# Two attentions whose stacks of Q and K are loaded by the batch in place of by the group of four heads

### Which function is being tuned?

```python
attn = jnp.einsum('bqhd,bkhd->bhqk', q, k) / scale      # scale = 4
mask = jnp.tril(jnp.ones((t, t), dtype=jnp.bool_))      # causal one only
attn = jnp.where(mask[None, None, :, :], attn, -1000000000.0)
attn = jax.nn.softmax(attn, axis=-1)
out = jnp.einsum('bhqk,bkhd->bqhd', attn, v).reshape(b, t, c)
```

### What does the change do?

From batch 2 on, the stacks of a batch come in twelve transfers of 256 KB, all 16 heads at once, issued in the first step of the batch before it, once the batch before that is done with its values. Before, the stacks of batch b + 2 were loaded in the steps of batch b and the first of b + 1, a group at a time. One semaphore for each buffer counts them, and TensorE waits for it once a batch, before the first scores by queries of that batch (two groups ahead). The loads of batches 0 and 1 stay as they were. The order of SyncE in the step of group 0 is: maxima, stacks, store of `att`.

```diff
+        def load_stacks(engine, b, p):
+
+            for dst, first, which in ((qs[p], 0, Q_PARTS), (ks[p], CB, K_PARTS)):
+                for n, part in enumerate(which):
+                    src = k.parts_dram[b, part, first:first + CB].rearrange("n p t -> (n p) t")
+                    engine.dma_start(dst[n * HD:(n + 1) * HD], src.rearrange("(h e) t -> e h t", e=HD)
+                                     ).then_inc(stack_loaded[p][0], 16)
...
-                before, _, of, group = moved(b, i, p, g, -1)
-                if isinstance(before, int) and not 0 <= before < B - 2:
-                    pass
-                else:
-                    sp.wait_ge(pv_done, U * before + J * (group + 1))
-                    load_group(before + 2, of, group)
+                if g == 0 and not (isinstance(b, int) and not 1 <= b < B - 1):
+                    sp.wait_ge(pv_done, U * b)
+                    load_stacks(sp, b + 1, 1 - p)
...
-                if n == 0:
+                if n == 0 and (g1 == 0 or isinstance(i1, int) and i1 == 0):
                     pe.wait_ge(stack_loaded[p1][g1], 16 * LOADS * (i1 + 1))
```

### What did one profiled run look like?

One profiled execution on the slowest core, in us unless ns is written; L12 is line 12 of the kernel. 1 busy time (PEld: TensorE's weight loads), 2 busy tenths in 40 slices (PEclk: granted clock), 3 DMA queues, 4 the chain that ended last, 5 costly groups with the idle time before them and its releaser, 6 DMA issues. The chain is left out here.

```text
span 3516.0 us, 59702 instructions
## 1 busy us (share of the span) xinstructions
PE 3217.7 (92%) x17236; PEld 1883.3 (54%) x17237; DVE 2323.5 (66%) x5671; ACT 1628.9 (46%) x2471; POOL 1465.6 (42%) x1848
## 2 busy tenths in 40 slices
PE   7999997998977999998799699999999874999998
PEld 3666664675653444444566333333333363788887
DVE  4656563676866888886466499999999577222222
ACT  2323322553543666666244267767767531233332
POOL 1545444445764444443366511111111066455554
PEclk8999998999997999999799799999999997999999
DMA  2000000002446434341356643333333263444442
GB/s 92 25 22 22 15 16 12 9 12 82 150 161 125 127 113 125 113 126 48 121 202 207 171 137 111 104 110 112 109 115 99 67 208 120 168 147 137 141 146 75
DMA packets 275180, 369.23 MB, mean 105 GB/s; under 512 B 46722, under 2 KB 232178, under 8 KB 275058
## 3 DMA queue, kind: packets, MB, share of 16 engines
q1 hardware_dynamic: 253042, 314.17, 27.7%
q0 software_dynamic: 18176, 50.49, 5.3%
q10 hardware_dynamic: 3840, 3.15, 0.7%
HBM read 249.17 MB, written 128.18 MB: 107 GB/s over the span
## 5 line engine op out<-in xcount | busy, mean ns | idle before, releaser
L1317 DVE TENSOR_REDUCE full_mx<-full_psS 128x1 f32<-128x512 f32 x1024 | 659.7, 687 | 76.0 <-PE full_psS L1170 73.3
L1259 ACT ACTIVATE full_pT<-full_psT 128x1024 f32<-128x1024 f32 x512 | 496.3, 1021 | 215.6 <-PE full_psT L1191 209.7
L1259 ACT ACTIVATE causal_pT<-causal_psT 128x1024 f32<-128x1024 f32 (+3 forms) x512 | 338.7, 710 | 216.3 <-PE causal_psT L1191 215.9
L1170 PE MATMUL full_psS<-full_ks,full_qs 96*128 96x512 bf16 x1024 | 356.5, 390 | 20.9 <-DMA full_ks<-parts_dram 19.0
L1384 POOL TENSOR_SCALAR_AFFINE_SELECT causal_pT<-causal_pT 128x256 f32<-128x256 f32 x512 | 205.0, 406 | 348.7 <-ACT causal_pT L1259 343.0
L1366 POOL DMA_DIRECT2D residual_dram<-x_res x64 | 36.2, 566 | 653.1 <-DMA full_qs<-full_mrow 653.1
L1191 PE MATMUL full_psT<-full_qs,full_ks 98*128 98x512 bf16 x1024 | 306.1, 380 | 0.3
L1317 DVE TENSOR_REDUCE causal_mx<-causal_psS 128x1 f32<-128x384 f32 (+1 forms) x512 | 301.1, 618 | 5.9 <-PE causal_psS L1174 3.3
L1170 PE MATMUL causal_psS<-causal_ks,causal_qs 96*128 96x128 bf16 (+3 forms) x1024 | 273.5, 310 | 22.4 <-DMA causal_ks<-parts_dram 19.4
L1170 PEld LDWEIGHTS full_psS<-full_ks,full_qs 96*128 96x128 bf16 x1024 | 98.7, 97 | 335.1 <-DVE full_mx L1317 221.9
L1202 PE MATMUL full_psO<-full_pT,full_vp 128*32 128x512 f32 x2048 | 272.8, 604 | 0.9 <-ACT full_pT L1259 0.6
(11 more groups left out here) (271 smaller groups left out, 5922.6 us busy)
## 6 DMA issues: line engine op xcount, KB each, us to landing
exp_w<-in_moe_W SPq DMA_DIRECT2D x35, 1024.0 KB, 7.1
parts_dram<-rot_parts SPq DMA_DIRECT2D x16, 1536.0 KB, 6.0
causal_qs<-parts_dram SPq DMA_DIRECT2D x384, 64.0 KB, 2.2
parts_dram<-mid_parts SPq DMA_DIRECT2D x16, 1536.0 KB, 6.0
full_qs<-parts_dram SPq DMA_DIRECT2D x384, 64.0 KB, 2.3
causal_ks<-parts_dram SPq DMA_DIRECT2D x360, 64.0 KB, 2.2
full_ks<-parts_dram SPq DMA_DIRECT2D x360, 64.0 KB, 2.7
exp_rt<-rows_dram SPq DMA_DIRECT2D x35, 260.0 KB, 3.0
```

Source lines behind the costliest of these rows:

```text
L1170: last = nc.tensor.matmul(psS[:, m, 0:seen(qt)], qs[p1][0:KS, h, qt * P:(qt + 1) * P], ks[p1][0:KS, h, 0:seen(qt)], start=True, stop=not b ...
L1259: nc.scalar.activation(pT[:, u % 2, 2 * pr:2 * pr + 2, first_q(u):T], psT[:, pr, :, first_q(u):T], ACT.Exp, scale=HD ** -0.5).then_inc(exp ...
L1317: nc.vector.reduce_max(out, scores, axis=AX.X).then_inc(max_done, 1)
```

### How fast was the old version?

| What | Value |
|---|---|
| time, median of 3 runs | 3517.14 us |
| the profiled execution's own time | 3517.9 us |
| its span in the trace | 3516.0 us |
| TensorE busy, whole span | 3217.7 us (92%) |
| VectorE / ScalarE busy, whole span | 2323.5 us (66%) / 1628.9 us (46%) |
| TensorE busy in the causal attention, 1400 to 1500 us | 99.94 of 100 us, granted clock 1.00 |
| TensorE busy in the full attention, 2600 to 2700 us | 99.97 of 100 us, granted clock 1.00 |
| VectorE busy in these two stretches | 90.01 us, 92.05 us |
| maxima of two groups in turn issued, causal | at 1500.63 and 1509.51 us: one group every 8.9 us |
| a 64 KB transfer of a stack, issue to landing | 2.2 us (causal), 2.3 us (Q, full), 2.7 us (K, full), median |
| the 1536 KB stores of the parts, issue to landing | 6.0 us, median |
| the 512 KB store of `att`, issue to landing, causal | 2.7 us, median |

### What happened to the run time?

New time over old: 1.1487, so slower.

The change makes the kernel slower by 14.9%: 4042.97 us (median of four runs, 4030.41 to 4044.0) against 3517.6 us before (four runs, 3515.21 to 3518.5), a ratio of 1.1487 with a 95% interval of 1.1463 to 1.151. The forecast was 3566 us, at most 3612.

What follows compares the result with a forecast made beforehand. The prediction took TensorE to bound both attentions: 3517 us plus 49 us of causal waits (3.5 us for each of 14 batches), nothing for the full attention or SyncE's saved issues, gave 3566 us, range 3522 to 3612 us.

Steps and rivals of the forecast that it cites:

- That TensorE bounds both attentions and any wait is paid in full: Both attentions: TensorE is busy all of its time at full clock, so whatever makes it wait is paid in full.
- That the issues saved on SyncE bring nothing: SyncE: 36 issues a batch fewer on an engine that bounds nothing; gain priced at zero.
- Which waits would arise: Causal attention: VectorE late by 3.5 us, TensorE by about 3, overlapping, in each of 14 batches; full attention: nothing counted.
- The new stacks, forecast to be just in time: Causal attention: block landing at about 1514.4, TensorE wanting the new stacks at about 1514.
- How long the block lasts: Stack loads: 3.15 MB at 307 GB/s, from 135 GB/s at share 0.44: 10.3 us, some 2 us more until landed.
- the 3.5 us priced for the causal attention: Causal attention: 3.5 us of waiting for each of 14 batches, 49 us in all.
- That what the change moves is the slack, with the store and the maxima behind the block: SyncE's queue: stacks come one and a half steps before needed, not over a batch early; att's store and maxima follow.
- The way to the other side: Block at the 1536 KB stores' pace, about 8 us: att's store late about 1 us or nothing; 3517 to 3520 us; within 0.2%: 0.13.

### Why the prediction named the right waits and missed their size tenfold

The kernel went from 3517.6 to 4042.97 us because the stacks of a batch, 3.15 MB, are now one block that must pass while three things wait, and this block moves at only 114 to 118 GB/s, because each of its transfers writes just 16 partitions of SBUF. With transfers of the same bytes in the same place that write 96 partitions the kernel took 3695.68 us: 347 of the 525 us go with the narrow destination, and the other 180 us are the price of a block in this place even at 247 to 261 GB/s. In one block of the causal attention, the store of `att` queued behind it let VectorE go on 30.1 us after the block's start; VectorE had wanted that after 10.5 us.

- **That TensorE bounds both attentions and any wait is paid in full**: right. The added waits of TensorE (451.5 us) and its longer busy time (59.8 us) give 511.3 of the 512.5 us.
- **That the issues saved on SyncE bring nothing**: right; no gain shows anywhere.
- **Which waits would arise** (VectorE for the store of `att`, TensorE for the maxima, both behind the block, once for each of 14 batches in an attention, overlapping): right for the causal attention, 14 waits of VectorE with 262.9 us in all; wrong for the full attention, where none was counted and 14 came. The times at which the two were wanted were right: 10.5 us after the block's start in the causal attention, 14.5 us in the full one, where 10.5 and 14.2 had been worked out. The new stacks, forecast to be just in time, landed 29.1 us after the block's start and 17.6 us late, which the wait for the maxima hid.
- **How long the block lasts**: this step failed. It took 135 GB/s at a DMA share of 0.44 in a burst of the loads before and divided one by the other, 307 GB/s, so 10.3 us. The share is no reserve of speed. Once these transfers queue up, a packet takes longer: 16 engines x 0.44 / (135 GB/s / 1.024 KB) is 53 ns a packet before, 16 x 1.13 / (118 / 1.024) is 157 ns in the block (and 16 x 1.05 / (261 / 1.024), 66 ns, with transfers that write 96 partitions). At 118 GB/s the block takes 26.7 us, 16.4 us more than forecast. Added to the 3.5 us priced for the causal attention this gives 19.9 us a batch; the waits of VectorE there are 18.8 us in the mean (262.9 / 14). In the full attention, the forecast had the store land 0.2 us before it was wanted, so the same 16.4 us make it 16.2 us late; the waits are 14.9 us (209.2 / 14).
- **What sets that rate** is the width of the destination. With the same bytes in the same place, 16 partitions a transfer gave 114 to 118 GB/s, 32 gave 201 to 203 (3753.5 us), and 96 gave 247 to 261 (3695.68 us). The wide runs also read other source rows, with strides of 32 and 96 KB within a partition. With 16 partitions a stride of 2 KB in place of 16 KB left the rate at 121 GB/s and the time at 4045.82 us, so no effect of the reads was seen; a narrow destination with the two large strides was not run, and to that extent the width is not the only thing that differs. The Trainium skill has this in "SBUF — State Buffer", section "Door 1: The DMA port swizzle": a transfer reaches only the ports of the partitions that it spans, partitions 0 to 15 four of sixteen, 0 to 31 eight; it states 104 and 189 GB/s for these at 1 MiB. The trace agrees within some 15%, a little above. No run here looks at a port by itself.
- **That what the change moves is the slack, with the store and the maxima behind the block**: right, and tested apart. With the block in its new place but in the old transfers of 64 KB the kernel took 3947.23 us; there SyncE's 48 issues, 23.2 us, are the block's length. With two halves, each loaded as soon as its heads were free, it took 3663.91 us, though these too write 16 partitions a transfer; TensorE did not wait for the stacks, and only half as much stood ahead of the store. So neither the place nor the rate makes the whole loss: a fast block in the late place still costs 180 us, slow halves with more time 146 us.
- **The clock was left out.** After the stalls the granted clock is 0.50, the 1.2 GHz level, and work goes on at it for a while: 59.8 us here, a term that the forecast put at nothing. In the six runs TensorE's busy time grew by 53.3 to 77.6 us, and it did not follow the length of the stalls: 73.5 us with the 96-partition destination, whose stalls are only 1.9 to 6.5 us. "TensorE: Matmul & The Clock Gate" of the Trainium skill, section "What's actually happening", tells it as a throttle that is the default and that activity releases. The rows agree: the clock falls to 0.50 during the wait and comes back while TensorE works (0.50, 0.74, 1.00 in the three stretches of 4 us after a stall).
- **The way to the other side** (large transfers faster than small ones, as the 1536 KB stores with 6.0 us to landing) took its pace from transfers that span 128 partitions. Those of the block span 16 and ran slower than the small ones: 118 against 135 GB/s.

With the maxima and the store issued by ScalarE on its own queue, the kernel took 3886.12 us, and TensorE still waited for the maxima, up to 11.0 us: two 4 KB transfers issued during a block released it 14.2 us later. "DMA: Bandwidth & Descriptors" of the Trainium skill, section "Issuing engines are not separate DMA queues", states that all issuers end on the same 16 engines and interleave. The trace agrees in so far as the second queue was no way past the block (the engines' share was 1.12 to 1.16 with both queues at work); in what order they took the packets no run shows. Nor would this queue have been enough: the last stack of that block landed at 1574.4, 29.5 us after the block's start. In no run were the stacks what ended TensorE's wait behind a block; where their landing was read, the maxima came later still. An estimate from the changed kernel's rows: without the waits for the store and the maxima, TensorE would still have waited 17.6 us for the stacks of the block shown.

### What carries over to other kernels?

Before loads are gathered into a block, ask how many partitions each transfer writes and what stands behind it in the queue: take the block's time from a stretch in which transfers of that width are really queued up, never from a rate divided by a share. Check also when the gathered data themselves are needed: a wait that ends later can hide that they are late. Gathering that costs slack pays only if the issues were what bounded; here they bounded nothing. A short wait of TensorE also has a second price, the lower clock behind it.

### What did the runs show of the hardware that was not expected?

- In the causal attention, the rate of queued loads of 1 KB packets rose with the partitions that one transfer writes: 114 to 123 GB/s for 16, 201 to 203 for 32, 247 to 261 for 96, all with a DMA share above 1.0. A full share says nothing of how many bytes move.
- Transfers of 64 KB to 16 partitions, issued every 0.48 us, moved 135 to 137 GB/s at a share of 0.47 to 0.48; queued ones of 256 KB to the same partitions 114 to 118.
- With the queue full, an issue of a K stack, 0.45 us in the median, took up to 2.8 us in the causal and 3.5 us in the full attention, so SyncE was held up as well.
- Small transfers on another engine's queue did not get past a block: 4 KB issued at 1548.46 released TensorE only at 1562.66.
- A stall of 5 us cost about as much clock as one of 19 us: TensorE's busy time grew by 73.5 us over 28 stalls of 1.9 to 6.5 us, and by 59.8 us over 28 stalls of 13.1 to 19.2 us.
